# Rounding the first weights of each projection ahead of its norm, in a four-layer graph and attention network on one core

## The chip, the cores and the metric

The kernel runs on one core of one Trainium2 chip. The metric is device time in microseconds (us), the median of the runs. TensorE (PE) multiplies, VectorE (DVE) and ScalarE (ACT) work on rows and drain PSUM, GpSimd (POOL) does elementwise work on SBUF, and SyncE (SP) issues every transfer. Each engine runs its own list of instructions in order, and semaphores are the only tie between the lists.

## The reference

The input x has 256 rows (nodes) of 768 features. Four layers follow one another, and each adds to x:

```python
xn = layernorm(x)
x = x + gnn(xn, edges) + mix(xn)        # first half of a layer
x = x + ffn(layernorm(x))               # second half of a layer
```

The second halves are, in layers 0 to 3: eight experts of which two are used for each row (a gate of 8 logits, then `gelu(x @ w1[e]) @ w2[e]`); an attention block with its own norm with weights g1 and biases b1 and, after it, a norm with g2 and b2 and a small MLP, for part of the rows; an attention whose heads are gated by 14 logits; and an attention whose query, key and value weights get adapters chosen by 8 logits. All of it is in float32.

## The kernel before

A tensor of 256 x 768 lies in SBUF in "token" form (128 partitions, 2 tiles t of rows, 768 columns) or in "feature" form (6 chunks c of 128 features on partitions, 256 columns). A weight is loaded by SP as panels of 128 x 2304 (1152 KB) into a ring of seven slots.

**Order.** The program is a list of stages. Each stage has a planned time and a part for each engine. In a segment with one lane the stages follow one another on each engine; where a segment has a graph lane G and a mix lane M, `side_by_side` merges the two by planned time. The first halves of the layers are such segments, the second halves have one lane S. The order on each engine is therefore fixed when the program is written, and a waiting instruction holds up all behind it on its engine.

**Exact products.** The linear layers ahead of a routing decision are done in three passes (`three_passes`, lines 341 to 343): weight and input are each split in a high part (rounded) and a low part. For a weight panel, ACT rounds 128 x 2304 in one instruction (`SplitPanel.round`, line 289), and POOL then subtracts in six pieces of 128 x 384 (`SplitPanel.subtract`, line 295). A `PanelParts` stage does this for a list of panels: `after` is waited for on ACT and on POOL. There are three pairs of buffers for the experts and two for the later layers, and a buffer is free when the last product that reads it is done.

**Norm and turn.** At the end of each half, the adds onto x are drained tile by tile (line 2853), with the statistics behind them (`TileNorm`, lines 838, 829, 832). POOL takes the inverse root (line 810), one small instruction for each tile, and DVE normalises (line 842). `TurnTiles` then transposes the result on PE (line 882), three PSUM tiles t, j of 128 x 256 for each of two row tiles. Where the input is to be split, ACT rounds each PSUM tile (line 898), DVE copies it (line 920) and subtracts (line 909). In layer 1 the copy is a scaling with a weight and a bias for each partition: two instructions of 128 x 128 for a PSUM tile (lines 3193 and 3239, both on DVE). `KeepWarm` puts n matmuls of 128 x 512 in bf16, whose result nobody reads, into PE's list between the last products and the transposes (line 2755). Behind the turn come the gate's logits (`Logits`, line 1716) in layers 0, 2 and 3.

**The end of layer 0's first half.** G's last work is the gated mixing of the graph network: DVE's lines 1412, 1413 and 1447 and ACT's lines 2860 and 1462, then transposes back (line 676) and the adds onto x. Before them DVE adds M's result (line 3108). All of POOL's gate sums (line 1331) are done by then.

Of the kernel before, what the change touches and what calls it, by code (L numbers as in the profile page):

```python
# [15 lines left out]
P = 128  # L16
# [838 lines left out]
class TurnTiles(Stage):  # L855
# [3 lines left out]
    def __init__(self, lane, k, x, out, normed, affine=None, parts=None, after=()):  # L859
# [3 lines left out]
        self.turns = [(t, j, lane.tile("V")) for t in range(NT) for j in range(KC // 2)]  # L863
# [8 lines left out]
        self.done = self.copied[-1]  # L872
        self.split = self.split_off[-1] if parts else None

# [14 lines left out]
    def a(self, act):  # L889
        if self.parts:  # L890
            wait_all(act, self.after)
            for (t, j, tile), mark in zip(self.turns, self.rounded):
                if self.affine:
                    act.wait_ge(*tile.drained.at)
                else:
                    act.wait_ge(*tile.filled.at)
                x = self.turned(t, j, tile)
                act.activation(self.place(self.parts[0], t, j), x, ACT.Copy).then_inc(*mark.by)
                yield self.time / len(self.turns)
# [12 lines left out]
    def v(self, dve):  # L912
        for n, (t, j, tile) in enumerate(self.turns):
            dve.wait_ge(*(self.rounded[n] if self.parts and not self.affine else tile.filled).at)
            if self.affine:
                for i in range(2):
                    c = 2 * j + i
                    ins = self.affine(dve, c, self.out[:, c, t * P:(t + 1) * P], tile.ps[:, i * P:(i + 1) * P])
            else:
                ins = dve.tensor_copy(self.place(self.out, t, j), tile.ps[:, 0:2 * P].rearrange("p (c n) -> p c n", c=2))  # L920
            ins.then_inc(*self.copied[n].by)
            if self.parts and n:
                self.low(dve, n - 1)
            yield self.time / len(self.turns)
        if self.parts:
            self.low(dve, len(self.turns) - 1)
# [1882 lines left out]
def copy(dst):  # L2809
    return lambda eng, i, ps: eng.tensor_copy(dst[:, i, :], ps)  # L2810
# [53 lines left out]
def build(nc, x_in, src, dst, edge_type, panels, cols, rows, narrow, shorts, query_t, b2, rand, head_mats,  # L2864
          a_t, bm, bb, out, last_layer=3):
    with ExitStack() as ctx:
# [239 lines left out]
        M.pace = 1.0  # L3106
        Idle(M, G.time() - gnn_out.time - 6.0 - M.time())
# [11 lines left out]
        def norm_by_tiles(producer, warm, parts=None, after=(), tiles_apart=True, out=XN):  # L3119

            n = TileNorm(S, k, X, out, 1e-5, small_g, producer=producer, tiles_apart=tiles_apart)
            KeepWarm(S, k, warm)
# [34 lines left out]
        if last_layer >= 1:  # L3157
# [34 lines left out]
            nT = TurnTiles(S, k, tok(4), fea(5), nrm.normed,  # L3192
                           affine=lambda eng, c, dst, ps: eng.tensor_scalar(dst, ps, k.col("g1", c), k.col("gb1", c),
                                                                            ALU.mult, ALU.add),
                           parts=later_parts, after=[mix1.done])
            qkv1 = PanelParts(S, k, [PANELS["l1_wq"]], later_buffers, after=[codes.done, codes.done_too]).parts
            qkv1 = qkv1 + PanelParts(S, k, [PANELS["l1_wq"] + 1], later_buffers, after=[mix1.done]).parts
# [439 lines left out]
```

## Time and profile before

| what | us |
|---|---|
| median of 3 runs | 1605.93 (1605.36 to 1615.04) |
| the profiled execution | 1610.71 |
| its span | 1608.9 |
| PE busy in the span | 1456.1 (91%) |
| DVE, POOL, ACT busy | 877.2, 596.3, 462.0 |
| rounding of panels on ACT (line 289), 34 | 2.13 each |

The profiled execution took 1610.71 us, 1.8 more than its span. PE is busy in nine tenths of it, at a granted clock of 0.942 on average. The time is thus lost in two ways: PE waits at the seams between halves of layers, and it multiplies at half clock for some microseconds behind such a wait.

### The profile page before, as it was taken

To read this page: it belongs to the slowest core of one execution; us is meant where nothing else is said; L and a number is where in the kernel's file an instruction comes from. 1 tells how busy PE (TensorE), PEld (TensorE's weight loads), DVE (VectorE), ACT (ScalarE), POOL (GpSimd) and SP (SyncE) were. 2 spreads that over 40 slices of the span, in tenths; PEclk is the share of its full clock that TensorE was granted. 3 is DMA by queue.
4 is the path that set the end of the run, shared out by engine and by line. 5 is a ranking of instruction groups with operands and counts; after the bars stand their busy time and mean duration, and the time that the engine had idled before them with its cause. 6 is when DMAs were issued, how large, how long until landed. Compare 5 with 4: busy or idle time off the path is not lost.

```text
span 1608.9 us, 17108 instructions
## 1 busy us (share of the span) xinstructions
PE 1456.1 (91%) x6613; PEld 1074.9 (67%) x6613; DVE 877.2 (55%) x1495; ACT 462.0 (29%) x879; POOL 596.3 (37%) x373
## 2 busy tenths in 40 slices
PE   6998987899999999989999878889998889897998
PEld 3575654576778866679976747655666757565774
DVE  5542979993029999462335651572225773556214
ACT  1002654541037765145301022400121230241113
POOL 0000977780019899079700007300003840000443
PEclk9999998799999999979999588999998999999899
DMA  5324322323344436173313034014406101421400
GB/s 184 147 107 125 98 102 59 123 114 128 131 141 155 125 116 239 56 291 127 121 75 158 1 128 156 22 59 167 177 8 267 40 0 50 189 70 41 196 1 20
DMA packets 30481, 181.73 MB, mean 113 GB/s; under 512 B 4657, under 2 KB 5169, under 8 KB 13753
## 3 DMA queue, kind: packets, MB, share of 16 engines
q1 hardware_dynamic: 30400, 180.64, 31.1%
q8 instruction: 53, 0.87, 0.2%
q14 instruction: 28, 0.22, 0.0%
HBM read 167.25 MB, written 0.79 MB: 104 GB/s over the span
## 4 chain that ended last, share of the span: by engine, by line
PE 70%; DVE 19%; issue 4%; POOL 3%; ACT 2%; DMA 2%; SPq 1%; DVEq 0%; ACTq 0%; POOLq 0%
PE bank L555 17%; PE bank L426 10%; PE bank L526 5%; DVE arena L1349 4%; PE bank L341 4%; PE bank L342 4%; PE bank L343 4%; PE bank L1266 3%; PE bank L612 3%; DVE arena L1372 2%; PE bank L3006 2%; POOL later_weight_low L295 2%; PE bank L2155 1%; PE bank L1055 1%; PE bank L1952 1%
## 5 line engine op out<-in xcount | busy, mean ns | idle before, releaser
L1331 POOL TENSOR_TENSOR arena<-arena 128x1536 f32<-128x1536 f32 (+1 forms) x96 | 323.0, 3385 | 221.4 <-ACT arena L1301 220.7
L555 PE MATMUL bank<-panel,arena 128*128 128x384 f32 x1008 | 347.2, 493 | 2.1 <-DVE arena L920 1.2
L555 PEld LDWEIGHTS bank<-panel,arena 128*128 128x128 f32 x1008 | 192.1, 193 | 121.4 <-issue 6.0
L426 PE MATMUL bank<-arena,panel 128*128 128x256 f32 x1044 | 255.0, 389 | 7.2 <-DVE arena L3239 3.1
L1301 ACT ACTIVATE arena<-bank 128x512 f32<-128x512 f32 x384 | 203.5, 601 | 138.6 <-PE bank L1266 80.2
L426 PEld LDWEIGHTS bank<-arena,panel 128*128 128x128 f32 x1044 | 202.1, 195 | 43.7 <-DVE arena L3239 3.3
L1349 DVE TENSOR_REDUCE arena<-arena 128x32 f32<-128x2048 f32 x96 | 219.5, 2286 | 4.4 <-POOL arena L1331 1.0
L810 POOL TENSOR_TENSOR small_g<-small_g,exponents 128x1 f32<-128x1 f32 x18 | 10.1, 564 | 486.9 <-DVE small_g L832 486.9
L1266 PE MATMUL bank<-gate_pairs,gate_stack 128*128 128x512 f32 x384 | 157.5, 502 | 23.3 <-ACT arena L1301 13.3
L295 POOL TENSOR_TENSOR later_weight_low<-panel,later_weight_high 128x384 fp32r<-128x384 f32 x108 | 112.2, 1077 | 64.6 <-ACT later_weight_high L289 64.6
L1266 PEld LDWEIGHTS bank<-gate_pairs,gate_stack 128*128 128x128 f32 x384 | 75.0, 199 | 61.9 <-ACT arena L1301 16.9
L2814 DVE COPY arena<-bank 128x384 f32<-128x384 f32 x52 | 28.8, 556 | 139.6 <-PE bank L555 112.3
L295 POOL TENSOR_TENSOR weight_low<-panel,weight_high 128x384 fp32r<-128x384 f32 x96 | 98.9, 1066 | 11.8 <-ACT weight_high L289 11.8
L2860 ACT ACTIVATE arena<-bank,cols 128x256 f32<-128x256 f32 x45 | 21.2, 479 | 237.4 <-PE bank L3006 187.3
L1372 DVE TENSOR_TENSOR arena<-arena,bank 128x512 f32<-128x512 f32 (+1 forms) x96 | 71.9, 749 | 32.1 <-ACT arena L1301 31.1
L526 PE MATMUL bank<-panel,arena 128*128 128x384 f32 x240 | 78.6, 488 | 4.2 <-DVE arena L2511 2.3
L526 PEld LDWEIGHTS bank<-panel,arena 128*128 128x128 f32 x240 | 45.3, 190 | 37.0 <-DVE arena L2511 3.1
L2853 DVE TENSOR_TENSOR arena<-bank,arena 128x384 f32<-128x384 f32 x44 | 24.4, 555 | 82.1 <-PE bank L526 47.4
L612 PE MATMUL bank<-panel,arena 128*128 128x384 f32 x192 | 66.8, 496 | 0.6 <-ACT arena L2860 0.6
L289 ACT ACTIVATE later_weight_high<-panel 128x2304 fp32r<-128x2304 f32 x18 | 38.0, 2128 | 99.1 <-PE bank L343 54.2
L2008 POOL TENSOR_TENSOR arena<-arena,small_m 128x512 f32<-128x512 f32 x36 | 37.3, 1039 | 53.5 <-DVE small_m L1995 34.0
L341 PE MATMUL bank<-later_input_high,later_weight_high 128*128 128x256 f32 x144 | 43.4, 301 | 13.9 <-issue 12.2
(386 smaller groups left out, 2325.2 us busy)
## 6 DMA issues: line engine op xcount, KB each, us to landing
panel<-in_panels SPq DMA_DIRECT2D x128, 1152.0 KB, 6.8
row_pair<-in_rows SPq DMA_DIRECT2D x14, 384.0 KB, 6.0
row<-in_rows SPq DMA_DIRECT2D x13, 384.0 KB, 5.6
gate_stack<-query_high SPq DMA_DIRECT2D x32, 96.0 KB, 2.2
gate_stack<-query_low SPq DMA_DIRECT2D x32, 96.0 KB, 2.1
gate_stack<-node_high SPq DMA_DIRECT2D x16, 192.0 KB, 2.7
gate_stack<-node_low SPq DMA_DIRECT2D x16, 192.0 KB, 3.2
arena<-in_x SPq DMA_DIRECT2D x2, 768.0 KB, 4.4
```

Source lines behind the costliest of these rows:

```text
L295: ins = pool.tensor_tensor(self.low[:, cut], self.load.ap[:, cut], self.high[:, cut], ALU.subtract)
L341: pe.matmul(ps, still[0], moving[0], start=start, stop=False)
L342: pe.matmul(ps, still[0], moving[1], start=False, stop=False)
L426: mm = pe.matmul(ps, w[:, c, o * P:(o + 1) * P], x[:, c, :], start=start, stop=stop)
L526: mm = pe.matmul(tiles[t].ps[:, 0:COLS], x[:, c, t * P:(t + 1) * P], w[:, c, :], start=(c == 0), stop=(c == KC - 1))
L555: mm = pe.matmul(ps, x[:, c, t * P:(t + 1) * P], w[:, c, :], start=start, stop=stop)
L612: mm = pe.matmul(tile.ps[:, 0:COLS], self.x[:, c, t * P:(t + 1) * P], w[:, c, :], start=(c == 0), stop=(c == KC - 1))
L1266: pe.matmul(tile.ps, self.stacks[b % 2][:, h, c * P:(c + 1) * P], self.pairs[:, n * 512:(n + 1) * 512], start=True, stop=True).then_inc(*t ...
L1301: act.activation(z[:, n * NB // 2:(n + 1) * NB // 2, h * LH:(h + 1) * LH], tile.ps.rearrange("p (n l) -> p n l", l=LH), ACT.Tanh, scale=0. ...
L1331: pool.tensor_tensor(z, z, q, ALU.mult).then_inc(*self.multiplied[i].by)
L1349: dve.tensor_reduce(self.out[:, c, b * NB:(b + 1) * NB], z, AX.X, ALU.add).then_inc(*self.summed[i].by)
L1372: self.lane.step("V", dve, dve.tensor_tensor(z, z, q, ALU.mult))
```

## The change

It has four parts. (1) The first weight panels of each split projection are rounded and subtracted earlier in the lists of ACT and POOL. For the experts, the first two panels of w1 move from behind the turn into lane M, with `after` the second gate sum, and their buffers are taken in the order 1, 2, 0. In layers 1, 2 and 3 the first panel is done ahead of the norm, with `after` the result that the half's last projection reads, and the second behind the norm's stage and ahead of the turn. (2) `TurnTiles` does the three copies of a row tile first and the three subtractions after them. (3) In layer 1, ACT does the scaled copy of the middle PSUM tile (j = 1) of each row tile. (4) `KeepWarm` gets longer at three places: 8 to 18 ahead of the experts, 20 to 26 in layer 1, 8 to 12 in layer 3.

```diff
+        self.every = [self.copied[-2], self.copied[-1]] if affine else [self.done]
+    def who(self, j):
+        return "A" if self.affine and j == 1 else "V"
+    def copy(self, eng, t, j, tile):
+        if not self.affine:
+            return eng.tensor_copy(self.place(self.out, t, j), self.turned(t, j, tile))
+        weight, bias = self.affine
+        for i in range(2):
...
+            if self.who(j) == "A":
+                ins = eng.activation(dst, ps, ACT.Identity, bias=b, scale=w)
+            else:
+                ins = eng.tensor_scalar(dst, ps, w, b, ALU.mult, ALU.add)
...
     def v(self, dve):
...
+        for t in range(NT):
+            turns = [(n, j, tile) for n, (t_, j, tile) in enumerate(self.turns) if t_ == t]
+            for n, j, tile in turns:
+                if self.who(j) == "V":
...
+                    self.copy(dve, t, j, tile).then_inc(*self.copied[n].by)
...
+            if self.parts:
+                for n, j, tile in turns:
+                    self.low(dve, n)
...
+        expert_buffers = SplitBuffers([weight_parts[i] for i in (1, 2, 0)])
+        first_experts = PanelParts(M, k, [PANELS["l0_w1"], PANELS["l0_w1"] + 1], expert_buffers,
+                                   after=[gates[1].done]).parts
...
-        t0 = norm_by_tiles(gnn_out, 8, input_chunks, [gnn_out.done], tiles_apart=False)
-        expert_buffers = SplitBuffers(weight_parts)
-        first_experts = PanelParts(S, k, [PANELS["l0_w1"], PANELS["l0_w1"] + 1, PANELS["l0_w2"]], expert_buffers,
-                                   after=[gnn_out.done]).parts
+        t0 = norm_by_tiles(gnn_out, 18, input_chunks, [gnn_out.done], tiles_apart=False)
+        first_experts = first_experts + PanelParts(S, k, [PANELS["l0_w2"]], expert_buffers, after=[gnn_out.done]).parts
...
+            qkv1 = PanelParts(S, k, [PANELS["l1_wq"]], later_buffers, after=[codes.done, codes.done_too]).parts
             hid = TileNorm(S, k, X, tok(3), 1e-5, small_g, producer=mix1)
             nrm = TileNorm(S, k, tok(3), tok(4), 1e-5, small_g, ready=hid.normed)
-            KeepWarm(S, k, 20)
+            qkv1 = qkv1 + PanelParts(S, k, [PANELS["l1_wq"] + 1], later_buffers, after=[mix1.done]).parts
+            KeepWarm(S, k, 26)
...
-                                after=[n2T.done])
+                                after=n2T.every)
...
-            t2b = norm_by_tiles(g2, 12, later_parts, [g2.done], out=tok(3))
-            qkv2 = PanelParts(S, k, [PANELS["l2_qkv"] + i for i in range(2)], later_buffers, after=[both.done]).parts
+            qkv2 = list(PanelParts(S, k, [PANELS["l2_qkv"]], later_buffers, after=[att.done]).parts)
...
+                qkv2.extend(PanelParts(S, k, [PANELS["l2_qkv"] + 1], later_buffers, after=[both.done]).parts)
...
-            t3b = norm_by_tiles(mix3, 8, later_parts, [mix3.done], out=tok(4))
+            qkv3 = list(PanelParts(S, k, [PANELS["l3_wq"]], later_buffers, after=[poly.done]).parts)
...
+            t3b = norm_by_tiles(mix3, 12, later_parts, [mix3.done], out=tok(4), second=second3)
```

How the order moves on the engines that the prediction speaks of: first POOL, from the end of the gate sums to layer 1's first panels, before.

```order
L1331 TENSOR_TENSOR arena<-arena 128x1408 x48
L810 TENSOR_TENSOR small_g<-small_g,exponents 128x1 x2
L295 TENSOR_TENSOR weight_low<-panel,weight_high 128x384 x96
L810 TENSOR_TENSOR small_g<-small_g,exponents 128x1 x2
L715 TENSOR_TENSOR small_m<-small_m,exponents 128x12
L810 TENSOR_TENSOR small_g<-small_g,exponents 128x1 x4
L295 TENSOR_TENSOR later_weight_low<-panel,later_weight_high 128x384 x36
```

And POOL at the same place with the change.

```order
L1346 TENSOR_TENSOR arena<-arena 128x1408 x48
L295 TENSOR_TENSOR weight_low<-panel,weight_high 128x384 x12
L810 TENSOR_TENSOR small_g<-small_g,exponents 128x1 x2
L295 TENSOR_TENSOR weight_low<-panel,weight_high 128x384 x84
L810 TENSOR_TENSOR small_g<-small_g,exponents 128x1 x2
L715 TENSOR_TENSOR small_m<-small_m,exponents 128x12
L295 TENSOR_TENSOR later_weight_low<-panel,later_weight_high 128x384 x6
L810 TENSOR_TENSOR small_g<-small_g,exponents 128x1 x4
L295 TENSOR_TENSOR later_weight_low<-panel,later_weight_high 128x384 x30
```

Twelve subtractions for the experts now stand ahead of the two inverse roots of their norm, and six for layer 1 ahead of its four. ACT ahead of the experts, before:

```order
L2860 ACTIVATE arena<-bank,cols 128x256 x3
L1462 ACTIVATE arena<-arena,cols 128x256 x3
L898 ACTIVATE input_high<-bank 128x2x128 x6
L289 ACTIVATE weight_high<-panel 128x2304 x3
L1751 ACT_TABLE_LOAD
```

And ACT with the change:

```order
L2875 ACTIVATE arena<-bank,cols 128x256 x3
L289 ACTIVATE weight_high<-panel 128x2304 x2
L1477 ACTIVATE arena<-arena,cols 128x256 x3
L916 ACTIVATE input_high<-bank 128x2x128 x6
L289 ACTIVATE weight_high<-panel 128x2304
```

Two roundings now stand between the sigmoids of the mixing's first half (line 2860 before, 2875 after) and those of its second (1462 before, 1477 after). On SP two panel loads move ahead of the fetch of x (line 2772 before, 2787 after).

## Rows read from the trace of the kernel before

**Rows 1.** The page, part 4: chain that ended last, by engine.

```profile
PE 70%; DVE 19%; issue 4%; POOL 3%; ACT 2%; DMA 2%; SPq 1%; DVEq 0%; ACTq 0%; POOLq 0%
```

**Rows 2.** Timeline before the experts: start, us, engine, operation, xcount [idle before, releaser].

```profile
669.83 1.21 ACT L2860 ACTIVATE arena<-bank,cols 128x256 f32<-128x256 f32 x3
...
673.53 1.75 DVE L3108 TENSOR_TENSOR arena<-arena 128x1536 f32<-128x1536 f32 x1
...
678.71 0.42 DVE L1413 TENSOR_TENSOR arena<-arena 128x256 f32<-128x256 f32 x1
...
684.14 0.67 DVE L842 TENSOR_SCALAR arena<-arena,small_g 128x768 f32<-128x768 f32 x1
...
688.97 0.41 DVE L920 COPY arena<-bank 128x256 f32<-128x256 f32 x1
...
689.44 5.29 PE L1716 MATMUL bank<-narrow,arena 128*128 128x8 f32 x24 [1.90 <-DVE arena L920]
...
690.12 12.55 POOL L295 TENSOR_TENSOR weight_low<-panel,weight_high 128x384 fp32r<-128x384 f32 x13 [4.89 <-ACT weight_high L289]
...
696.00 0.55 PE L341 MATMUL bank<-input_high,weight_high 128*128 128x256 f32 x1 [1.27 <-DVE arena L1725]
```

**Rows 3.** Timeline of VectorE with and without GpSimd at work.

```profile
697.89 0.93 DVE L1687 TENSOR_TENSOR arena<-arena,rank 128x16 f32<-128x16 f32 x1
...
1247.13 0.18 DVE L1687 TENSOR_TENSOR arena<-arena,rank 128x20 f32<-128x20 f32 x1
...
1261.15 2.44 DVE L2606 TENSOR_TENSOR arena<-arena 128x1536 f32<-128x1536 f32 x1
...
1265.41 1.03 DVE L2608 TENSOR_SCALAR small_g<-small_g 128x24 f32<-128x24 f32 x1
```

**Rows 4.** Timeline of SyncE's queue ahead of the experts.

```profile
640.26 0.38 SPq L2772 DMA_DIRECT2D arena<-in_x  x1
```

**Rows 5.** Timeline of layer 1's second half, all engines.

```profile
931.42 0.77 ACT L2243 ACTIVATE arena<-bank 64x256 f32<-64x256 f32 x2 [0.96 <-PE bank L2164]
...
947.85 4.48 PE L2755 MATMUL bank<-iota,ident 128*128 128x512 bf16 x20
...
955.35 0.68 DVE L842 TENSOR_SCALAR arena<-arena,small_g 128x768 f32<-128x768 f32 x1 [0.66 <-POOL small_g L810]
...
961.69 4.12 ACT L289 ACTIVATE later_weight_high<-panel 128x2304 fp32r<-128x2304 f32 x2
961.81 0.42 DVE L909 TENSOR_TENSOR later_input_low<-arena,later_input_high 128x256 fp32r<-128x256 f32 x1 [0.15 <-ACT later_input_high L898]
963.96 11.52 POOL L295 TENSOR_TENSOR later_weight_low<-panel,later_weight_high 128x384 fp32r<-128x384 f32 x12 [8.64 <-ACT later_weight_high L289]
...
969.82 0.55 PE L341 MATMUL bank<-later_input_high,later_weight_high 128*128 128x256 f32 x1 [12.19 <-issue]
```

**Rows 6.** Windows: busy time by engine (instructions), PEclk, DMA share, GB/s.

```profile
969.80:975.70 5.90, 5.88 (x28) 5.90 (x29) 0.48 (x1) 0.00 (x0) 5.68 (x6) 0.50 0.72 267
1082.00:1088.00 6.00, 5.90 (x14) 4.73 (x15) 3.48 (x3) 0.37 (x1) 0.00 (x0) 0.50 0.00 0
```

**Rows 7.** Timeline of TensorE, layer 1's last linear layer; and line 3239.

```profile
L3239 DVE TENSOR_SCALAR arena<-bank,cols x12: 402/402/409, 1078.1 to 1081.6; 128x128 f32<-128x128 f32 x12
...
1078.15 0.87 PE L882 MATMUL bank<-ident,arena 128*128 128x128 f32 x6 [0.53 <-DVE arena L842]
1082.10 11.08 PE L426 MATMUL bank<-arena,panel 128*128 128x256 f32 x36 [3.08 <-DVE arena L3239]
```

**Rows 8.** Timeline of layer 2's second half.

```profile
1234.12 4.48 PE L1716 MATMUL bank<-narrow,arena 128*128 128x14 f32 x24 [2.56 <-DVE arena L920]
...
1240.12 0.66 PE L341 MATMUL bank<-later_weight_high,later_input_high 128*128 128x384 f32 x1 [1.52 <-issue]
```

**Rows 9.** Timeline of layer 3's second half, TensorE.

```profile
1492.86 7.81 PE L2755 MATMUL bank<-iota,ident 128*128 128x512 bf16 x24
1500.88 0.38 PE L1769 MATMUL bank<-ident,arena 128*8 128x128 f32 x2 [0.21 <-DVE arena L3462]
```

More of the change, by code:

```diff
@@ L862, in __init__ @@
         self.after = after
-        self.turns = [(t, j, lane.tile("V")) for t in range(NT) for j in range(KC // 2)]
+        self.turns = [(t, j, lane.tile(self.who(j))) for t in range(NT) for j in range(KC // 2)]
         self.rounded = [lane.mark("A") for _ in self.turns] if parts else []
@@ L891, in a @@
             wait_all(act, self.after)
[L892 to L899, printed above, removed]
+        for n, (t, j, tile) in enumerate(self.turns):
+            if self.who(j) == "A":
+                act.wait_ge(*tile.filled.at)
+                self.copy(act, t, j, tile).then_inc(*self.copied[n].by)
+            if self.parts:
+                act.wait_ge(*(tile.drained if self.affine else tile.filled).at)
+                act.activation(self.place(self.parts[0], t, j), self.turned(t, j, tile), ACT.Copy).then_inc(
+                    *self.rounded[n].by)
+            yield self.time / len(self.turns)
     def turned(self, t, j, tile):
@@ L912, in v @@
     def v(self, dve):
[L913 to L926, printed above, removed]
+        for t in range(NT):
+            turns = [(n, j, tile) for n, (t_, j, tile) in enumerate(self.turns) if t_ == t]
+            for n, j, tile in turns:
+                if self.who(j) == "V":
+                    dve.wait_ge(*(self.rounded[n] if self.parts and not self.affine else tile.filled).at)
+                    self.copy(dve, t, j, tile).then_inc(*self.copied[n].by)
+                yield self.time / len(self.turns)
+            if self.parts:
+                for n, j, tile in turns:
+                    self.low(dve, n)
 class Graph(Stage):
@@ L3117, in build, with norm_by_tiles @@
         turned_places = places(20, 3) + places(16, 2)[1:]
-        def norm_by_tiles(producer, warm, parts=None, after=(), tiles_apart=True, out=XN):
+        def norm_by_tiles(producer, warm, parts=None, after=(), tiles_apart=True, out=XN, second=None):
             n = TileNorm(S, k, X, out, 1e-5, small_g, producer=producer, tiles_apart=tiles_apart)
+            if second:
+                second()
             KeepWarm(S, k, warm)
@@ L3322, in build, with second2 @@
             segments.append((S,))
-            t2b = norm_by_tiles(g2, 12, later_parts, [g2.done], out=tok(3))
-            qkv2 = PanelParts(S, k, [PANELS["l2_qkv"] + i for i in range(2)], later_buffers, after=[both.done]).parts
+            qkv2 = list(PanelParts(S, k, [PANELS["l2_qkv"]], later_buffers, after=[att.done]).parts)
+            def second2():
+                qkv2.extend(PanelParts(S, k, [PANELS["l2_qkv"] + 1], later_buffers, after=[both.done]).parts)
+            t2b = norm_by_tiles(g2, 12, later_parts, [g2.done], out=tok(3), second=second2)
             E2 = 14
@@ L3448, in build, with second3 @@
             segments.append((S,))
[L3449 removed]
+            qkv3 = list(PanelParts(S, k, [PANELS["l3_wq"]], later_buffers, after=[poly.done]).parts)
+            def second3():
+                qkv3.extend(PanelParts(S, k, [PANELS["l3_wq"] + 1], later_buffers, after=[mix3.done]).parts)
+            t3b = norm_by_tiles(mix3, 12, later_parts, [mix3.done], out=tok(4), second=second3)
             EX, RK = 8, 16
[L3451 removed]
             bm_place, bb_place = u(7, 2)[:, 0:3 * D], u(9, 2)[0:EX, 0:3 * D]
```

13 lines of the change are left out of this document (6 added, 7 removed).

## The prediction

> **What bounds the kernel now.** I read the chain of waits first: PE has 70% of it, DVE 19%, POOL 3% [rows 1]. So most of the time is products that this change doesn't touch. What it can touch are the seams between halves of layers, and there I read the timeline. Ahead of the experts, the logits end and the first product follows at 696.00, 1.27 us later, since POOL began the first panel's six subtractions only at 690.12 and takes 0.97 us for each [rows 2]. In layer 1 the last piece of the split input is done at 962.23, but the first product comes at 969.82 after 12.19 us of idle PE, when POOL, which began at 963.96, has finished six subtractions [rows 5]. In layer 2 the same wait is 1.52 us [rows 8]. In layer 3 a filler and a chain of DVE stand between logits and products, so no such wait shows [rows 9]. Behind the long gaps PE runs at a granted clock of 0.50, its lower level of 1.2 GHz, for about 6 us [rows 6].
>
> **The change, seam by seam.**
>
> *Layer 1 (gain).* The first panel's rounding needs the result that ACT's line 2243 completes, at 932.2; with 2.06 us for it and 5.8 for six subtractions it is ready near 940.3, before the norm ends [rows 5]. The second panel's subtractions start right behind the last inverse root, at 955.3. Products can then start when the input is split. Were DVE and ACT undisturbed that stays about 962.3: DVE is relieved of four drains of 0.34 us, but its subtractions wait for ACT, which now does drains and roundings by turns (a drain of 128 x 128 on ACT has no row here; between half of a 0.42 us rounding and the whole, I take 0.35). That bound is a gain of 969.8 - 962.3 = 7.5. But DVE and POOL disturb one another. A small subtraction of two SBUF operands took 0.93 us while POOL subtracted and 0.18 without; the 1536-wide product took 2.44, against 1.75 for the like of it in a quiet time; a scaling of only 24 elements out of SBUF took 1.03 [rows 2, 3]. In layer 1 the normalising of line 842 starts at 955.35, together with POOL, and the first three or four subtractions of line 909 read SBUF twice. At 0.7 for each that would be 2.8 to 3.5, a part of it hidden in waits for ACT. I take 2.5 and so a **gain of 5.0** (4.5 to 7.5). The six longer fillers cost nothing: 20 take 4.48 [rows 5], six more 1.3, and they end before the transposes at 953.85, which the norm sets. PE still idles for over 5 us, so the half clock behind the gap stays. The two buffers pass the whole shift on: each later panel waits for the end of an earlier group of products.
>
> *Layer 0 (loss).* ACT is free at 671.04 [rows 2]; two roundings of 2.13 us end at 675.3, and POOL starts its twelve subtractions at 673.2. They cover just the stretch in which DVE finishes the graph network: line 3108 (1.75 us at 673.53) and six gated mixes of 0.42 us, the last at 678.71 [rows 2], all with two SBUF operands. Seven waits at 0.7 are 4.9 us; 0.6 is hidden, as DVE waited for PE once there. So the adds onto x start 4.3 later. POOL in turn is held by those seven: 12 x 0.97 + 1.75 + 6 x 0.42 = 15.9 us, thus busy until 689.1. The inverse roots stand behind all of it, with the statistics ready near 688.4; the first normalising comes about 0.6 after 689.1, at 689.7 instead of 684.14, the second about 5.2 later than before. From there the chain to the logits is as before, less one subtraction of 0.33 that no longer stands before the last copy [rows 2]. The logits start 4.9 later, and the wait of 1.27 behind them is gone: net 3.6. The 18 fillers run when PE has idled for six microseconds; at half clock one takes twice the 0.22 of layer 1 [rows 5], and they end near the transposes. I add 0.4: a **loss of 4.0**. Bounds: without any waits of DVE for POOL the twelve subtractions end at 684.8, the normalising slips 0.9, and the seam gains 0.7; with 0.97 for each wait and the fillers all at half clock it loses 7. The two roundings themselves delay ACT's line 1462 to 675.4, but DVE reaches its result only after line 3108, so they hide; should that cover go they cost up to 1.8. The fetch of x slips behind two panel loads from 640.26 [rows 4] to about 652, when the second slot is free; line 3108 needs it at 673.5, so that is hidden too.
>
> The Trainium skill ("SBUF — State Buffer", Who interferes with whom) has the loser wait for the whole instruction of the other. By that each of the seven waits would be 0.97 and not 0.7, and the loss 1.9 larger; the rows of line 1687 show 0.75, and the sum goes by them.
>
> *Layer 1's last norm (gain).* Twelve drains at 0.33 from start to start stand between the second normalising and line 426's start at 1082.10 [rows 7]. With eight on DVE and four on ACT beside them that is 4 x 0.33 = 1.3 less. ACT's next table load falls behind its drains, but its next user is 5 us away. PE's clock fell just ahead of 1082.10 and then stood at 0.50 for six microseconds [rows 6]; I count 0.3 for a first moment at full clock: **gain 1.6** (0 to 4.6, the last if the clock doesn't fall: 6.05 us at half is 3.0).
>
> *Layer 2 (gain).* The first panel is rounded near 1210 and subtracted by 1218. The second's subtractions start beside line 842 of the second row tile, which may cost it 0.9; the copies come 0.33 earlier. The wait of 1.52 [rows 8] goes: **gain 1.0** (-0.2 to 1.9).
>
> *Layer 3 (gain).* Four more fillers end 0.85 later, about when the transposes can go: 0.3 lost, about as much back from the copies. DVE's routing chain is freed of POOL after 1490, some 3 us, but the 24 fillers (7.81 us) ended just 0.2 ahead of that chain [rows 9], so PE's list holds the gain back. What is left comes from the clock: a later filler lets it fall later, by 0.9, within the logits, and half of the work in that time is saved twice, at the logits' end and at the filler's. **Gain 1.1** (-0.5 to 3.3).
>
> Layer 0's other order, layers 1 to 3's first halves and all products stay.
>
> **Sum**: +4.0 - 5.0 - 1.6 - 1.0 - 1.1 = -4.7. Against the profiled execution's 1610.71 that is 1606.0; it ran 4.78 above the median of the runs, so the prediction for the median is 1605.93 - 4.7 = **1601.2 us**.
>
> **Rivals.**
>
> *No port waits where I see them.* Then layer 0 gains 0.7, layer 1 7.4, layer 2 1.8: -0.7 - 7.4 - 1.6 - 1.8 - 1.1 = -12.6, 1593.3. For it: no 256-wide mix ran beside POOL in this trace, so its wait is inferred from other shapes. Against: the 0.93 and the 2.44 [rows 3]. Chance 0.17.
>
> *The clock stays up.* The longer fillers and shorter gaps keep PE at 2.4 GHz through the experts' logits (5.29 us at half [rows 2], so 2.6) and line 426 (3.0 more): -4.7 - 5.6 = -10.3, 1595.6. For it: the gap ahead of line 426 shrinks from 3.08 to 1.8. Against: ahead of the experts the gap grows at its front. Chance 0.14.
>
> *The experts' seam eats all gains (slower).* Place: the inverse roots behind the twelve subtractions and the filler behind the late transposes. If each mix waits 0.97, and all 18 fillers run at half clock (0.43 each, 7.7 us from about 687), the transposes start near 694.5 and not 684.87, and the first product comes at 696.0 + 9.6 - 0.3 - 1.3 = 704.0 or, with the rounding delay of 1.8 too, at 705.8: +9.8 against gains of 8.7, 1607.0. It decides when the experts start after 704.7. Chance 0.10.
>
> *Layer 1's wait comes back.* The panels there are split early, but the third one, which must wait for a buffer, becomes the bound and gives the 5.0 back: 1606.2. Against: its wait starts with the first group's end, which moves along. Chance 0.07.
>
> **How the numbers follow.** The forecast keeps 0.52. The range of the median is 1592 to 1609: from the case without port waits to the slower one, with 2 us for the spread of runs. One per cent, 16 us, is about what can be told from no change: none of the cases reaches it alone. Faster by over 1% needs the first two rivals together, 0.04; slower by over 1% needs something I haven't seen, 0.02; within it 0.94.
>
> **What would show it.** The experts' first product near 700 in the trace, 4 us later than 696.00, with lines 1412 and 1413 (1427 and 1428 in the new file) near 1.1 us; the roots of that norm directly behind POOL's twelfth subtraction. In layer 1, products 2 to 3 us behind the time that the norm and turn had before, with no POOL wait ahead. Line 426 behind the last norm 1.3 earlier against its normalising. If the mixes stay at 0.42, my loss is wrong; if the experts' logits take well under 5 us, the clock is.

## The result and the profile after

Over 11 runs of each, the changed kernel has a median of 1600.59 us (1597.38 to 1605.21) and the one before 1608.48 us (1605.04 to 1615.04): ratio 0.9945, 95% interval 0.9932 to 0.9959, or 8.8 us less (6.6 to 10.9). (The ratio is estimated from all the runs; the quotient of the two medians is 0.9951.) I had forecast 1601.2, but from a lower median of the kernel before (1605.93), so what compares is the difference: -4.7 forecast, -8.8 measured. The number is near, the gain about double. The profiled executions differ as the runs do, by 8.6 us of span (1608.9 to 1600.3).

**How I compare two traces.** Before and after run the same instructions outside the seams, so at each landmark (the same DVE instruction in both) the difference of start times gives a *shift*. Ahead of the experts' norm, ACT's line 2875 (2860 before) starts at 668.20 and not 669.83 [rows 2]: a shift of -1.64, while nothing that was changed has run yet. It is chance: the kernels below that share this code have shifts of -1.27 to +0.35 there. About half of it arises near 20 us, where PE stood at its lower clock in the profile of before (0.67 from 20 to 25 us) and not in that of after (1.00). Between these two profiles the change therefore brings -1.64 to -8.6, **-7.0 us**. "Against the work ahead" below means: less the shift at the last landmark before that seam.

Layer 0 in the profile of after: the timeline of POOL, DVE and PE (start, duration, engine, line; releaser of the idle time in brackets):

```profile
671.56 14.11 POOL L295 TENSOR_TENSOR weight_low<-panel,weight_high 128x384 fp32r<-128x384 f32 x12 [28.82 <-ACT weight_high L289]
685.63 1.30 POOL L810 TENSOR_TENSOR small_g<-small_g,exponents 128x1 f32<-128x1 f32 x2
...
671.89 2.29 DVE L3126 TENSOR_TENSOR arena<-arena 128x1536 f32<-128x1536 f32 x1
...
674.56 0.76 DVE L1427 TENSOR_TENSOR arena<-arena 128x256 f32<-128x256 f32 x1
675.35 1.10 DVE L1428 TENSOR_TENSOR arena<-arena 128x256 f32<-128x256 f32 x1
...
678.65 1.21 DVE L1427 TENSOR_TENSOR arena<-arena 128x256 f32<-128x256 f32 x1
...
680.91 0.54 DVE L2868 TENSOR_TENSOR arena<-bank,arena 128x384 f32<-128x384 f32 x1
...
686.21 1.43 DVE L842 TENSOR_SCALAR arena<-arena,small_g 128x768 f32<-128x768 f32 x2
...
691.10 5.29 PE L1731 MATMUL bank<-narrow,arena 128*128 128x8 f32 x24 [2.52 <-DVE arena L881]
696.24 0.56 PE L341 MATMUL bank<-input_high,weight_high 128*128 128x256 f32 x1
```

The mixes take 0.76 to 1.21 us and not 0.42 while POOL subtracts, and line 3126 takes 2.29 and not 1.75. Here only instructions with two SBUF operands are slowed; line 2868, which reads one operand from PSUM, takes its 0.54. POOL is held too: 14.11 us for twelve, 1.18 each on average against 0.97 alone [rows 2]. Most of that falls on one subtraction, the one that runs into line 3126:

```profile
672.53 2.51 POOL L295 TENSOR_TENSOR weight_low<-panel,weight_high 128x384 fp32r<-128x384 f32 x1
```

The roots stand directly behind, but the statistics of the second row tile are done only at 686.08, after POOL's twelfth subtraction (685.67). The first product comes at 696.24; with the shift of 1.64 that is 697.88 against 696.00 [rows 2]: **1.9 us lost**.

Layer 1, first the attention's turn, then the last norm, and the products behind each:

```profile
935.81 5.77 POOL L295 TENSOR_TENSOR later_weight_low<-panel,later_weight_high 128x384 fp32r<-128x384 f32 x6 [69.97 <-ACT later_weight_high L289]
...
956.53 6.62 POOL L295 TENSOR_TENSOR later_weight_low<-panel,later_weight_high 128x384 fp32r<-128x384 f32 x6
956.60 1.34 DVE L842 TENSOR_SCALAR arena<-arena,small_g 128x768 f32<-128x768 f32 x1 [0.66 <-POOL small_g L810]
...
960.52 1.77 DVE L928 TENSOR_TENSOR later_input_low<-arena,later_input_high 128x256 fp32r<-128x256 f32 x2 [0.49 <-ACT later_input_high L916]
...
965.38 0.58 PE L341 MATMUL bank<-later_input_high,later_weight_high 128*128 128x256 f32 x1 [6.51 <-DVE later_input_low L928]
...
1073.41 2.64 DVE L890 TENSOR_SCALAR arena<-bank,cols 128x128 f32<-128x128 f32 x8
...
1076.15 9.70 PE L426 MATMUL bank<-arena,panel 128*128 128x256 f32 x36 [1.85 <-issue]
...
1099.55 12.92 PE L555 MATMUL bank<-panel,arena 128*128 128x384 f32 x34 [1.24 <-DVE arena L881]
```

The products now wait for DVE's last subtraction and no longer for POOL. Against the work ahead (shift +1.25 there) the first product stands at 964.13, before 969.82 [rows 5]: **5.7 gained**. Line 842 waits for POOL as forecast (1.34 against 0.68). At the last norm line 426 starts 1.2 us sooner behind the normalising and takes 9.70 us and not 11.08 [rows 7]: 2.6 gained. But line 555, two stages on, runs partly at the lower clock, and 1.7 of it is gone again by 1105.

Layers 2 and 3, PE; ahead of them, the drain in layer 2 from which the shift is taken, before and after:

```profile
1213.28 0.56 DVE L2843 TENSOR_TENSOR arena<-bank,row 128x384 f32<-128x384 f32 x1 [3.68 <-PE bank L555]
...
1206.21 0.56 DVE L2858 TENSOR_TENSOR arena<-bank,row 128x384 f32<-128x384 f32 x1 [2.36 <-PE bank L555]
...
1227.38 5.30 PE L1731 MATMUL bank<-narrow,arena 128*128 128x14 f32 x24 [2.23 <-DVE arena L881]
1232.52 0.67 PE L341 MATMUL bank<-later_weight_high,later_input_high 128*128 128x384 f32 x1
...
1479.35 5.29 PE L1731 MATMUL bank<-narrow,arena 128*128 128x8 f32 x24 [2.61 <-DVE arena L881]
...
1485.73 6.51 PE L2770 MATMUL bank<-iota,ident 128*128 128x512 bf16 x21 [0.22 <-issue]
1492.08 0.38 PE L1784 MATMUL bank<-ident,arena 128*8 128x128 f32 x2
```

Layer 2's POOL wait is gone. Where the shift is taken matters here. Just ahead of this drain some products of line 555 ran at the lower clock in the profile of before and at the full one in that of after, and the shift goes from -5.75 to -7.07; that isn't the seam's doing. From the drain on, the first product stands at 1239.59, not 1240.12 [rows 8]: 0.5 gained. In layer 3 it is the other way round: line 526 ran at the lower clock in after, and the shift goes from -9.23 to -8.43 by the drain at 1461.37 (1469.79 before). From there the first product (1496.59, or 1505.02) is 0.2 earlier than before (1505.19); the fillers hold PE while the routing chain is done already at 1489.1.

### The profile page after: what moved, and what is told of

It is laid out like the page before. It is cut to its first block, busy times and chain, and to the rows that moved or that the text cites. A ratio compares the mean times of both kernels' runs of the same rounds, so it can differ in the third digit from the quotient of the medians.

```text
span 1600.3 us, 17139 instructions
## 1 busy us (share of the span) xinstructions
PE 1457.9 (91%) x6619; PEld 1076.9 (67%) x6633; DVE 870.2 (54%) x1487; ACT 464.5 (29%) x887; POOL 598.4 (37%) x373
## 4 chain that ended last, share of the span: by engine, by line
PE 70%; DVE 18%; issue 3%; POOL 3%; ACT 3%; DMA 2%; SPq 1%; DVEq 0%; ACTq 0%; POOLq 0%
PE bank L555 17%; PE bank L426 10%; PE bank L526 5%; DVE arena L1364 5%; PE bank L341 4%; PE bank L342 4%; PE bank L343 4%; PE bank L1281 3%; PE bank L612 3%; DVE arena L1387 2%; PE bank L3021 2%; POOL later_weight_low L295 2%; PE bank L2170 1%; PE bank L1070 1%; PE bank L1967 1%
## 5 line engine op out<-in xcount | busy, mean ns | idle before, releaser
L2034 ACT ACTIVATE arena<-bank,small_m 128x256 f32<-128x256 f32 x72 | 33.3, 469 | 75.7 <-DVE small_m L2005 67.1
## 6 DMA issues: line engine op xcount, KB each, us to landing
row_pair<-in_rows SPq DMA_DIRECT2D x14, 384.0 KB, 10.1
```

## The experiments

A cost that the traces make plain needs a measure. While PE's granted clock is 0.50 its work takes twice as long (a product of line 555 starts every 0.64 us there, and every 0.32 at 1.00), so I take busy time times (1 - granted clock), summed over windows of 1 us, as **time lost to the clock**; "rest" is the difference of time that is left without it (waits, idle time). Both are against the profile of before, from 640 us to the end. The measure counts every slow microsecond of PE, whether or not anything waited for it. And each profile is one execution: that of l1_undone took 11.9 us more than its kernel's median, those of l23_undone and filler3 4.4 and 4.6 less.

| kernel | ratio to before (95%) | profile, us | lost to the clock | rest |
|---|---|---|---|---|
| after | 0.9945 (0.9932 to 0.9959) | -7.0 | +0.7 | -7.7 |
| l0_undone | 0.9951 (0.9932 to 0.9970) | -7.1 | +2.4 | -9.4 |
| l1_undone | 0.9980 (0.9957 to 1.0003) | +6.6 | +8.9 | -2.3 |
| drains_undone | 1.0019 (1.0007 to 1.0031) | +3.6 | +8.7 | -5.2 |
| l23_undone | 0.9969 (0.9955 to 0.9983) | -10.1 | -4.0 | -6.1 |
| drains_only | 0.9961 (0.9944 to 0.9978) | -7.1 | -4.2 | -2.9 |
| l0_split | 0.9931 (0.9910 to 0.9951) | -10.6 | -2.3 | -8.3 |
| l0_early | 0.9943 (0.9920 to 0.9966) | -10.6 | -0.6 | -10.0 |
| filler3 | 0.9977 (0.9961 to 0.9994) | -7.3 | +0.7 | -8.0 |
| warm_mid | 0.9933 (0.9915 to 0.9952) | -10.8 | -5.7 | -5.1 |
| early_warm | 0.9913 (0.9893 to 0.9932) | -13.8 | -6.7 | -7.2 |
| early_warm_l1 | 0.9913 (0.9894 to 0.9933) | -13.6 | -9.4 | -4.2 |
| all_seams | 0.9872 (0.9856 to 0.9889) | -20.7 | -9.3 | -11.4 |

The first product behind a seam, against the work ahead, came out the same within 0.02 us in most kernels whose code there is the same (layer 0: 696.00, 695.99 and 695.98 with the old code; layer 1: 964.13 to 964.17 with the new one; layer 2: 1239.58 to 1239.60 in after and five others; layer 3 less so, 1504.56 to 1505.02), so a seam is judged by it, and the whole by the ratio.

**l0_undone**: layer 0 as before.

```diff
-        first_experts = PanelParts(M, ... two panels ..., after=[gates[1].done]).parts
+        first_experts = PanelParts(S, ... three panels, behind the turn ..., after=[gnn_out.done]).parts
```

> The changed kernel with layer 0 as before (the experts' first three panels split behind the turn, 8 fillers); layers 1 to 3 keep the change. The changed kernel stood at 0.9945 of the one before, -8.8 us. Theory (POOL's twelve subtractions, now beside DVE's gated mixes, cost layer 0 about 2 us net): this kernel is 2 us faster than the changed one, -10.8 us, 0.9933. Rival (the early split gains at the experts too, since the wait of 1.27 us for POOL goes): about 1 us slower than the changed one, -7.8, 0.9951. In the trace the experts' first product comes 1.9 to 2.1 us earlier after the end of ACT's line 2875 than in the changed kernel (theory), mixes at 0.42 us.

The first product is back at 695.99: 1.9 us earlier than in the changed kernel, as the theory says. The run times can't tell the theory from its rival (0.9951, and 1.7 us more lost to the clock than in after).

**l1_undone**: layer 1's panels behind the turn again.

```diff
-            qkv1 = PanelParts(...); norms; qkv1 + PanelParts(...); KeepWarm(S, k, 26); nT = TurnTiles(...)
+            norms; KeepWarm(S, k, 20); nT = TurnTiles(...); qkv1 = PanelParts(...) + PanelParts(...)
```

> The changed kernel with only the split of layer 1's first attention weights put back behind the turn (20 fillers); the shared drains and copies ahead of subtractions stay. Theory (the idle PE ahead of those products was POOL's doing, and the gain of 5.7 us read there goes through to the end): -8.8 + 5.7 = -3.1 us, 0.9981, and the first product waits for POOL's line 295 again. Rival (later panels, which wait for buffers, give part of the gain back): -6 or more, 0.9963 or lower, with the shift that is lost at the seam reappearing by the time layer 1's last norm begins.

```profile
966.95 6.71 POOL L295 TENSOR_TENSOR later_weight_low<-panel,later_weight_high 128x384 fp32r<-128x384 f32 x7 [8.79 <-ACT later_weight_high L289]
972.80 0.55 PE L341 MATMUL bank<-later_input_high,later_weight_high 128*128 128x256 f32 x1 [12.34 <-issue]
```

The wait for POOL is back, the product at 969.96 against the work ahead: 5.8 later, and the ratio as the theory had it. The profiled execution (span 1615.4) is far above this kernel's median of 1605.31, so its loss to the clock isn't the usual one. The rival falls: nothing of the gain reappears in the rest.

**drains_undone**: all scaled drains on DVE.

```diff
-        return "A" if self.affine and j == 1 else "V"
+        return "V"
```

> The changed kernel with all scaled drains of the two layer-1 turns on DVE (copies ahead of subtractions stay). Theory (ACT's share takes 1.2 us off the stretch ahead of line 426 behind the last norm and 1.4 us more through the clock; a few tenths in the attention's turn): -8.8 + 2.6 + 0.4 = -5.8 us, 0.9964; line 426's 36 products take about 11 us again and not 9.70. Rival (the clock would have stood so anyway, only the drains themselves count): -7.4, 0.9954. Third (in the attention's turn DVE is freed of waits for ACT, which there rounds and drains by turns, and that turn gets shorter): -8, 0.995.

All three theories miss: this one word costs 11.9 us (0.74% of 1608.5) and makes the kernel slower than before. At the attention's turn the first product comes 0.85 later, at the last norm line 426 starts 1.3 later; of the 10.6 us between the two profiles the rest has 2.5. The clock has the other 8.0. And that is no chance of one execution: over the whole span the granted clock was 0.939 to 0.943 in the twelve runs of this kernel and 0.944 to 0.950 in the eleven of after. The timeline of PE in this kernel:

```profile
1083.09 10.78 PE L426 MATMUL bank<-arena,panel 128*128 128x256 f32 x36 [3.12 <-DVE arena L890]
...
1107.57 10.91 PE L555 MATMUL bank<-panel,arena 128*128 128x384 f32 x33 [1.24 <-DVE arena L881]
```

Granted clocks in this kernel (columns: window, its length, PE busy, granted clock, DMA share, GB/s):

```profile
985.00:991.00 6.00, 5.87 (x36) 0.72 0.73 262
1020.00:1025.00 5.00, 5.00 (x28) 0.66 0.02 3
```

And in after:

```profile
985.00:991.00 6.00, 6.00 (x52) 1.00 0.68 243
1020.00:1025.00 5.00, 5.00 (x42) 1.00 0.00 0
```

In the windows at 985 and 1020 PE is busy almost throughout in both kernels, yet here it is at its lower level for a part of them and in after it isn't. Just ahead of each stands a gap of PE, and both kernels have it; here first this kernel, then after:

```profile
985.13 0.39 PE L341 MATMUL bank<-later_input_high,later_weight_high 128*128 128x256 f32 x1 [1.74 <-POOL later_weight_low L295]
...
1019.75 0.63 PE L1988 MATMUL bank<-ident,arena 128*128 128x128 f32 x4 [2.35 <-POOL arena L2023]
```

```profile
982.60 0.39 PE L341 MATMUL bank<-later_input_high,later_weight_high 128*128 128x256 f32 x1 [1.74 <-POOL later_weight_low L295]
...
1015.72 0.63 PE L1988 MATMUL bank<-ident,arena 128*128 128x128 f32 x4 [2.34 <-POOL arena L2023]
```

In this kernel the clock falls about 1 us behind the end of each gap; in after it passes the same gaps at 1.00. The seam that differs lies 15 us or more ahead. Such a stretch costs about 1.7 us.

**l23_undone**: layers 2 and 3 as before (the edits are those of the diff, taken back).

> The changed kernel with the panels' split of layers 2 and 3 put back behind the turn (3: 8 fillers). In the changed kernel's trace the shift against before grew by 0.7 us over layer 2's seam, by 2 within layer 2's products and the graph part of layer 3, and fell by 1.2 over layer 3's seam. Theory (layer 2's seam gains about 1, layer 3's nothing, the rest is chance): -8.8 + 1 = -7.8, 0.9951. Rival (the early split has the 2 us too, since later panels are fetched earlier): -5.8, 0.9964.

The rest gains 1.6 us less than in after; layer 2's first product comes 0.5 later (1240.11 against 1239.59) and stands where it stood before, layer 3's 0.2 later (1505.17). So at the seams the early panels there are worth 0.7 us, near the theory's 1. The clock ahead of layer 2's seam isn't theirs: near 1200 after and this kernel both lose 1.5 us to it, and the kernel before 3.0. The ratio is near the rival's, 3.9 us slower than after, though the profiled execution shows 4.7 us *less* lost to the clock than after's. So the traces speak for the theory and the times for the rival, and the scatter is as large as what was to be measured: this experiment doesn't decide.

**drains_only**: the kernel before, with the new turn alone (all panels and fillers as before).

> The kernel before, with only the change in the turn of tiles: copies ahead of subtractions, and half of layer 1's scaled drains on ACT; all panels are split where they were, fillers as before. Undoing ACT's drains alone took 11.5 us off the changed kernel's lead (1.0019 against 0.9945), of which the trace gave 2.4 to the drains and 9.5 to stretches at the lower clock. Theory (the drains are worth 2.4 at the last norm, 0 to 1 in the attention's turn, 0.3 at each of the three logits, and the rest of the 11.5 was the clock falling elsewhere): -3 us by what engines wait for, and -7 to +4 with the clock; the time lost to the lower clock differs from that of the kernel before by several us. Rival (the drains are worth 11 us wherever they are): -11, 0.993.

The rest is -2.9 us, and the theory stands in the main: 2.6 at the last norm (line 426 again in 9.70 us), nothing at the attention's turn (969.95), where POOL still sets the end, and nothing of the 0.3 at the logits of layers 0 and 2 (695.98 and 1240.11). The rival of 11 us wherever they are falls.

**l0_split**: only the experts' first panel early, the second behind the roots.

> The changed kernel with only the experts' first panel split early and the second one behind the norm's inverse roots, as layer 2 has it. Theory (each mix waits only while POOL subtracts; six subtractions end near 678): four mixes of six at 0.9 to 1.1 us, the adds 1 us earlier than in the changed kernel, the normalising of the second tile and some small subtractions wait for POOL instead (0.7 once or twice); together 0.5 to 1.5 us earlier at the experts, -9.8, 0.9939. Rival (the second panel's subtractions now end behind the logits and the second group of products waits): slower than the changed kernel by 1 or more, 0.995.

```profile
673.16 8.02 POOL L295 TENSOR_TENSOR weight_low<-panel,weight_high 128x384 fp32r<-128x384 f32 x6 [28.80 <-ACT weight_high L289]
```

Half the subtractions free nobody sooner: beside line 3126 and the mixes six took 8.02 us, of which one, beside line 3126, 2.52 and four 1.17 to 1.18 each, and five of six mixes were still slowed. The first product is 0.1 earlier than after's, so the theory's 0.5 to 1.5 is missed; the second panel is in time, so the rival falls too. What the ratio of 0.9931 holds beyond after's isn't this seam's.

**l0_early**: both panels split while ACT and POOL have nothing to do.

```diff
+        early_parts = PanelPartsEarly(M, 60.0, [gates[1].done])   # ACT and POOL rows, ahead of line 2875's
         partial_alpha(1)
         fc2 = ...
-        first_experts = PanelParts(M, k, ...).parts
+        first_experts = [SplitPanel(M, ...) for i in range(2)]; early_parts.parts = first_experts
+        PanelLoads(M, first_experts)                            # the loads keep their place
```

> The changed kernel, with the experts' first two panels rounded ahead of ACT's line 2875 and subtracted at once, while ACT has nothing to do for 21 us and POOL for 29 (the loads keep their place). In the changed kernel's trace POOL's twelve subtractions stood beside six mixes and the add of line 3126, and the span from ACT's line 2875 to the experts' first drains was 2.4 us longer than before. Theory (that overlap is the whole of layer 0's loss, and without it the early split gains): mixes at 0.42 us, POOL done by 671, the experts' drains 3 to 4 us earlier against line 2875 than in the changed kernel; in time -8.8 - 3.5 = -12.3 us, 0.9924. Rival (the 18 fillers and the lower clock behind the gap hold layer 0, not the overlap): 0 to 1 us earlier, 0.994. Where stretches of lower clock fall elsewhere, the time can differ by a few us more; the seam is judged by the trace.

```profile
655.93 2.12 ACT L289 ACTIVATE weight_high<-panel 128x2304 fp32r<-128x2304 f32 x1 [6.89 <-DMA panel<-in_panels]
658.07 1.28 ACT L2907 ACT_TABLE_LOAD   x1
...
658.13 5.77 POOL L295 TENSOR_TENSOR weight_low<-panel,weight_high 128x384 fp32r<-128x384 f32 x6 [3.18 <-ACT weight_high L289]
...
671.78 1.75 DVE L3160 TENSOR_TENSOR arena<-arena 128x1536 f32<-128x1536 f32 x1
...
677.41 0.42 DVE L1460 TENSOR_TENSOR arena<-arena 128x256 f32<-128x256 f32 x1
...
688.60 5.29 PE L1763 MATMUL bank<-narrow,arena 128*128 128x8 f32 x24 [2.23 <-DVE arena L913]
693.75 0.56 PE L341 MATMUL bank<-input_high,weight_high 128*128 128x256 f32 x1
```

Mixes at 0.42, line 3160 (3126) at 1.75, POOL done at 663.9 (the first panel's six subtractions ran from 649.18, the second's are the ones shown): the first product stands at 694.25 against the work ahead, 3.6 us earlier than in after and 1.8 earlier than before. The theory holds, and the rival falls. 1.35 of it is a by-product: ACT's table load stood behind its wait for PE and now lies in the idle time ahead of it (658.07, in after 666.90). The ratio of 0.9943 doesn't show the gain; it is within its interval of after's.

**filler3**: 14 fillers instead of 24 behind layer 3's logits.

> The changed kernel with 14 fillers and not 24 behind layer 3's logits. In its trace the routing chain on DVE was done at 1489.1 while the fillers held PE until 1492. Theory (the fillers bind there): the turn of the combination weights starts 2.5 to 3 us earlier and this goes through: -8.8 - 2.7 = -11.5, 0.9929. Rival (the shorter filler leaves PE idle, and the clock stays at its lower level for longer, which eats the gain): 0.9945 or above.

```profile
1487.70 0.38 PE L1784 MATMUL bank<-ident,arena 128*8 128x128 f32 x2
1489.98 4.54 PE L2650 MATMUL bank<-row_pair,arena 128*128 128x128 f32 x24 [1.91 <-issue]
```

The turn of the weights comes 2.2 us earlier against the work ahead, but then PE waits 1.91 us, and line 2650 takes 4.54 and not 2.92 us at the lower clock. So the first product comes 1.4 us later than in after, and the ratio is worse (0.9977): the rival, joined by a wait that I hadn't seen.

**warm_mid**: 8 more fillers between transposes and logits in layers 0, 2 and 3.

```diff
+            if parts is not None:
+                KeepWarm(S, k, 8)
```

> The changed kernel with 8 more fillers between the transposes and the logits in layers 0, 2 and 3, where PE idles for 2.5 us and then runs the logits in 5.3 us at the lower clock. Theory (that idle stretch is what keeps the clock low through the logits): the logits take 2.7 us and the first products run at full clock, 3 to 5 us less per seam, up to -8.8 - 12 = -20.8, 0.987. Rival (the clock falls for the long gap ahead of the transposes, whatever follows): the logits take 5.3 us as before, the fillers run at the lower clock, 3.5 us against 2.5 of idle time, and the kernel gets 1 us longer at each seam: -5.8, 0.9964.

```profile
688.78 1.89 PE L2770 MATMUL bank<-iota,ident 128*128 128x512 bf16 x8
691.47 2.85 PE L1731 MATMUL bank<-narrow,arena 128*128 128x8 f32 x24 [0.80 <-DVE arena L881]
694.17 0.36 PE L341 MATMUL bank<-input_high,weight_high 128*128 128x256 f32 x1
```

The logits take 2.85 us and not 5.29 in all three layers: there the theory's mechanism holds. But the first products don't stay at full clock; in layer 0 they take 0.42 us each from 694.51 on, where 0.28 is the time at full clock. In layer 3, line 2650 waits 2.85 us for its matrix. The profile gains 3.8 us, the ratio 1.9, and not 12.

**early_warm** and **early_warm_l1**: l0_early and warm_mid together; then also `KeepWarm(S, k, 22)` behind layer 1's attention turn.

> Two edits that each moved their own seam, together on the changed kernel: the experts' panels split ahead of ACT's line 2875, and 8 fillers between transposes and logits of layers 0, 2 and 3. At layer 0's seam the first stood 5.0 us and the second 3.0 us earlier than the changed kernel. Theory (they add, but for the part of the clock's loss that both save): -8.8 - 5.0 - 2 (layer 0's logits at full clock) - 3 (layers 2 and 3) = about -18, 0.988. Rival (with the gap ahead of the transposes shorter, the clock falls within the logits or behind the first products, and gives back what was won, as it did in the kernel with the shorter filler): -11, 0.993.

> The kernel above with 22 fillers more behind layer 1's attention turn, where PE idles for 6.5 us between its last transposes and the first product and then runs at the lower clock. Theory (PE's idleness ahead of those products lowers the clock): the 5 us at the lower clock, 2.6 us of time lost, go: 2.5 us faster than the kernel above. Rival (the clock falls there for the gap ahead, during the norm, and the fillers run at half): they take up to 9.5 us instead of 4.9, and delay the products by up to 3 us: slower than the kernel above by 1 to 3.

In early_warm the first product of layer 0 is at 691.81, 6.1 earlier than after's, and the ratio 0.9913, between theory and rival. In early_warm_l1 the fillers of layer 1 (21 in 4.91 us) ran at full clock, and line 341's first products take 0.28 and not 0.41. But 1.4 us on, from 960.06, they take about 0.41 again (granted clock 0.66 from 960 to 965). From 640 us on the profile is no shorter than early_warm's (-13.6 and -13.8), and the ratio is the same: neither theory is borne out. The wait in layer 3 was 1.25 us in early_warm and 4.07 in early_warm_l1:

```profile
1482.93 4.25 PE L2682 MATMUL bank<-row_pair,arena 128*128 128x128 f32 x24 [4.07 <-issue]
```

**all_seams**: early_warm_l1 with that matrix loaded ahead and 16 fillers in layer 3.

```diff
+            a_row = S.row(a_t)
+            RowLoads(S, [a_row])          # ahead of the fetch of the B matrices
             fetch = Fetch(S, adapters_arrived, ...)
-            KeepWarm(S, k, 24)
+            KeepWarm(S, k, 16)
```

> The kernel with the fillers of layers 0 to 3 and the early experts' split (0.9913), with layer 3's seam mended too: there line 2650's products waited 4.1 us for the adapters' A matrix, which stood on SP's queue behind the fetch of the B matrices and four panels (5.9 MB ahead of it); it is now loaded ahead of them, and 16 fillers and not 24 follow the logits, since the routing chain on DVE ends 4.3 us behind them and 24 fillers take 6.8. Theory (that wait replaced what the fillers had won in layer 3): the adapters' products directly behind the turn of the weights, the first product of layer 3's attention 5 us earlier, and 3 to 5 us less at the end, -17 to -19, 0.989. Rival (the clock falls in the midst of the products behind it and takes most of it, as it did where the filler alone was cut): -14, 0.9913, with line 341's first products 5 us earlier and the end only 1 us.

```profile
1473.31 5.08 PE L2810 MATMUL bank<-iota,ident 128*128 128x512 bf16 x15
1478.23 0.38 PE L1825 MATMUL bank<-ident,arena 128*8 128x128 f32 x2
1478.45 2.84 PE L2690 MATMUL bank<-row_pair,arena 128*128 128x128 f32 x24
1482.34 0.44 PE L1825 MATMUL bank<-ident,arena 128*128 128x128 f32 x2 [1.04 <-DVE arena L2703]
```

The wait is gone, though shorter fillers alone brought one (filler3), so it was the load's. It fits that in the four kernels with the wait the products begin 15.6 to 17.0 us after the load's issue, whenever that is; here it is issued 60 us earlier (at 1406.37, in early_warm_l1 at 1465.94). And the products start 7.4 us earlier against the work ahead than in early_warm_l1. 1591.40 against 1611.78 us, 0.9872: it beats both kernels, and the theory's 0.989.

No kernel takes back the longer fillers of part (4) alone; what they are worth by themselves isn't shown by a run.

## Why the prediction was right and where it missed

The difference of -4.7 came near the seams' measured -5.4 partly by luck: the loss in layer 0 was priced 2.1 too high and layer 1's gain 0.7 too low, while the gains of the last norm, of layer 2 and of layer 3 were priced 0.7, 0.5 and 0.9 too high.

- **The path.** Right: seams, not products, carried most of it, and POOL was layer 1's bound. l1_undone brings the 5.8 us back.
- **Layer 1's attention, -5.0.** Measured -5.7. The wait of line 842 came as said. Missed in size: the drains on ACT were put at nothing here; with early panels they give 0.85.
- **Layer 0, +4.0.** Direction and mechanism right, size off: +1.9. The failed term is POOL's share. I let POOL wait for the whole of every DVE instruction (15.9 us for twelve) and each DVE instruction for 0.7; the waits measured 0.34 to 0.79 and came to 4.2 in all, and POOL's twelve took 14.11. The adds came 3.5 later (4.3 said), the logits 3.3 (4.9 said). So POOL was not the last to be ready, as I had it: by the time its twelfth subtraction ended, DVE's own delay of 3.5 had put the second tile's statistics behind it. Nor did the 0.4 for the fillers arise: they end as the first tile is normalised (686.9). By the Trainium skill ("SBUF — State Buffer", Who interferes with whom), whichever of the two issues first has the shared ports for its whole instruction, and the second one to issue blocks until the first finishes. The trace agrees: a wait lasts for what is left of the other's instruction. Line 3126 began 0.33 us into a subtraction and took 0.54 longer; the subtraction that began at 672.53, with line 3126 running until 674.18, took 1.54 longer than 0.97. So the 0.97 for each wait that I had read out of that rule is its upper bound, and POOL lost 2.5 us in all where I had counted 4.3.
- **Last norm, -1.6.** Measured -2.6 at the seam: the drains gave 1.2 (1.3 said), the clock 1.4 (0.3 said). Line 555 gave 1.7 back, a step that the forecast didn't have. Net -0.9.
- **Layer 2, -1.0.** Measured -0.5, all of it the early panels' (l23_undone). The 0.3 for earlier copies didn't show.
- **Layer 3, -1.1.** Measured -0.2, less than the 0.5 by which kernels with the same code there differ. That the fillers hold back the gain of the routing chain was right; the gain that I had hoped for from the clock did not come.
- **"All products stay".** Wrong in the timing: the seams' terms come to -5.4 of the -7.0. The clock near 1200 took 1.3 more off; other stretches gave and took 1 to 2 us each, and I can't assign them. How large such stretches are between kernels with the same code shows between layer 0's seam and 931: the six kernels with early panels beside the mixes and no fillers added there have lost 2.9 us against before, but of the two with the old layer 0 l0_undone has lost nothing and drains_only has gained 3.8.
- **Rivals.** No port waits: refuted (0.76 to 1.21 beside 0.42). The clock stays up: the logits took 5.29 and 5.30 us, but 1.4 us of it came true at line 426. The slower one: its place was right, its price was not. Layer 1's wait came back in no kernel with early panels; the wait for POOL at the next group of products, 1.74 us, is as long in before as in after.

What the forecast had no room for is the clock: between kernels that differ by one word it was worth 8 us in the profiles, more than any term of my sum, and their granted clocks differ in all runs.

## What to carry to other kernels

Work moved ahead of a seam is free only where the engine beside it doesn't need what it uses: the same twelve subtractions cost 1.9 us beside the mixes and nothing in the idle stretch 13 to 22 us earlier (the first product 1.8 us sooner than before, 1.35 of it the table load), so look for that stretch in the timeline before choosing the place. Judge a seam by its first product against the last work ahead of it, behind any slow stretch of PE, and the whole by repeated runs, since the clock can hide or feign more than the edit is worth. When a wait at a seam is removed, read which load or filler is next at once: layer 3's matrix, queued behind 5.9 MB, ate what the fillers had won, until it was moved.

## What the hardware showed that I had not expected

- PE's clock falls to its lower level behind short gaps too, when PE is busy again: about 1 us behind gaps of 1.74 and 2.35 us in drains_undone (0.72 and 0.66 in the windows at 985 and 1020), and 1.4 us behind one of 1.78 us in early_warm_l1; in after the same two gaps pass at 1.00. What makes it fall in the one kernel and not in the other was not settled.
- Eight fillers (1.9 us) between transposes and logits halved the logits' time in warm_mid, from 5.29 to 2.85 us, in three layers of three, though the longer gap before the transposes stayed. They don't always: in early_warm layer 3's logits took 4.11 us behind the same eight.
- A subtraction of POOL takes 0.97 us alone, 1.17 beside DVE's mixes of 128x256, and 2.51 beside the add of 128x1536.
